# Identity matmuls into free banks at the begin of each iteration of a decoder-layer kernel

### What does this kernel compute?

```python
x = _layernorm(x + _L0_attn_ref(x, Wq, bq, Wk, bk, Wv, bv, Wo, bo))   # causal attention, 16 heads of 32
x = _layernorm(x + _L0_xattn_ref(16, 256, 512, time_decay, time_first, x, ctx_2048))  # WKV recurrence over time
x = _layernorm(x + _L0_ffn_ref(x, W_gate, W_qkv))     # top-1 gated heads: 16 query heads, one shared key and value
...
# attention: q, k, v = h @ W.T + b; scores = q k^T / sqrt(32); causal softmax; o = attn v; o @ Wo.T + bo
# recurrence: y_t = (e1 * aa + e2 * vt) / (e1 * bb + e2), with a running maximum in the exponents
# third part: gating = softmax(x @ W_gate.T); k and v of the arg-max head; causal attention of 16 q heads on them
```

### What does the change do?

A helper `keep` issues matmuls that multiply the bf16 identity by itself (128 rows of contraction, 256 columns) into a bank that holds nothing needed at that moment. Nothing reads what they write. It is called at six calls in five places of an iteration's begin: into pp, po, pp, pp, and twice into one sk bank while the next row's first scores are made, 36 matmuls per iteration in all. In the first place a wait for pp being free is moved ahead of it; `sq_a(t + 1, 0, ...)` is cut into two calls.

```diff
@@ -444,6 +444,13 @@
+            def keep(bank, count, rows=P):
+
+                for _ in range(count):
+                    T.matmul(bank[0:rows, 0:S].rearrange("p (h k) -> p h k", h=TT), ident_b[:, 0:rows],
+                             ident_b[:].unsqueeze(1).to_broadcast([P, TT, P]), start=True, stop=True,
+                             skip_group_check=True)
@@ -659,6 +666,8 @@
                 if do_a:
                     sq_a(t, 1, 0, 1)
                     sk_a(t, 0, 2)
+                    pe.wait_ge(pa_free, PA_JOBS * t + PA_V + 1)
+                    keep(pp, 6)
                     sq_a(t, 1, 2)
                     project_a(t, PA_V + 1)
                     max_a(t, 1)
@@ -666,6 +675,7 @@
                     pe.wait_ge(pa_free, values_done(t))
                     wait(pe, f_norm, NG * b)
                     wait(pe, a_norm, NG * t)
+                    keep(po, 4, HD + 1)
                     values_a(t, 0)
                 if prev:
                     y_transpose(b, 1)
@@ -676,8 +686,10 @@
                     sq_a(t, 2, 0, 1)
                     sk_a(t, 1, 2)
                     out_transpose(t, 0, a_free, A_JOBS * t + A_OT[0])
+                    keep(pp, 8)
                     sq_a(t, 2, 2)
                 if prev:
+                    keep(pp, 6)
                     x2_transpose(b)
                 if do_a:
                     values_a(t, 1)
@@ -801,7 +813,10 @@
                 if nxt:
                     wait(pe, f_max, TILES * t)
                     wait(pe, a_max, TILES * (t + 1))
-                    sq_a(t + 1, 0, 0, 1, 2)
+                    keep(sk[0], 8)
+                    sq_a(t + 1, 0, 0, 1)
+                    keep(sk[0], 4)
+                    sq_a(t + 1, 0, 2)
                 if prev:
                     turn_f(b, 3)
                 if do_a:
```

### What does the profiler show before the change?

One profiled execution on the slowest core, in us unless ns is written; L12 is line 12 of the kernel. 1 busy time (PEld: TensorE's weight loads), 2 busy tenths in 40 slices (PEclk: granted clock), 3 DMA queues, 4 the chain that ended last, 5 costly groups with the idle time before them and its releaser, 6 DMA issues.

```text
span 1821.6 us, 29982 instructions
## 1 busy us (share of the span) xinstructions
PE 1506.1 (83%) x9792; PEld 1181.8 (65%) x9792; DVE 1192.3 (65%) x2423; ACT 575.3 (32%) x1296; POOL 519.5 (29%) x701
## 2 busy tenths in 40 slices
PE   4667888889898888979798898989889897988746
PEld 4445666767676676766677676667767666776433
DVE  3346585757758585776858576685857768585754
ACT  2223242423324332332423233242323323242312
POOL 1024150422415142240504233051423305141330
PEclk8668999999899998999999998999999998999979
DMA  5223232221323222132322213232221323222010
GB/s 139 87 62 79 53 74 74 65 67 44 81 52 83 68 66 59 44 81 52 87 64 64 61 44 81 52 87 64 67 58 44 83 51 87 64 67 60 21 46 13
DMA packets 63282, 118.24 MB, mean 65 GB/s; under 512 B 14480, under 2 KB 32912, under 8 KB 63248
## 3 DMA queue, kind: packets, MB, share of 16 engines
q1 hardware_dynamic: 63248, 117.80, 25.5%
HBM read 32.81 MB, written 8.39 MB: 23 GB/s over the span
## 4 chain that ended last, share of the span: by engine, by line
PE 49%; DVE 28%; issue 11%; DMA 4%; ACT 3%; POOL 3%; SPq 1%; DVEq 1%; ACTq 0%; POOLq 0%
PE pp L399 10%; PE pp L400 9%; PE pp L401 9%; DVE neg_max L1116 4%; PE po L495 3%; DMA q_stack<-max_rows 3%; PE sq L443 3%; PE po L509 2%; PE sq L422 2%; DVE w_val L1292 2%; DVE o_tok L1141 2%; DVE w_max L1196 2%; DVE stats L1147 2%; DVE w_max L1169 2%; PE po L499 2%
## 5 line engine op out<-in xcount | busy, mean ns | idle before, releaser
L856 ACT ACTIVATE prob<-sk 128x512 f32<-128x512 f32 x384 | 215.6, 596 | 446.5 <-PE sk L422 446.3
L1116 DVE TENSOR_REDUCE neg_max<-sq 128x2 f32<-128x512 f32 (+1 forms) x384 | 249.9, 678 | 50.9 <-PE sq L422 44.7
L399 PE MATMUL pp<-xt_hi,w_hi 128*128 128x256 f32 x768 | 233.1, 303 | 30.8 <-DVE w_lo L1103 14.3
L400 PE MATMUL pp<-xt_lo,w_hi 128*128 128x256 f32 x768 | 221.4, 288 | 0.0
L401 PE MATMUL pp<-xt_hi,w_lo 128*128 128x256 f32 x768 | 220.9, 288 | 0.0
L399 PE MATMUL pp<-w_hi,xt_hi 128*128 128x512 f32 x384 | 169.5, 442 | 26.2 <-DVE w_val L1292 21.9
L399 PEld LDWEIGHTS pp<-xt_hi,w_hi 128*128 128x128 f32 x768 | 151.9, 198 | 38.8 <-issue 22.5
L1140 DVE RECIPROCAL o_rec<-po 128x8 f32<-128x8 f32 x128 | 25.9, 202 | 204.1 <-PE po L509 204.0
L400 PE MATMUL pp<-w_lo,xt_hi 128*128 128x512 f32 x384 | 159.1, 414 | 0.0
L1517 POOL TENSOR_TENSOR xt_lo<-x_raw,xt_hi 128x1024 fp32r<-128x1024 f32 x16 | 38.0, 2375 | 422.0 <-ACT xt_hi L922 422.0
L401 PE MATMUL pp<-w_hi,xt_lo 128*128 128x512 f32 x384 | 157.3, 410 | 0.0
(11 more groups left out here) (155 smaller groups left out, 3556.3 us busy)
## 6 DMA issues: line engine op xcount, KB each, us to landing
q_stack<-q_hi SPq DMA_DIRECT2D x256, 128.0 KB, 2.3
q_stack<-q_lo SPq DMA_DIRECT2D x128, 128.0 KB, 2.3
k_stack<-k_hi SPq DMA_DIRECT2D x128, 128.0 KB, 2.3
x_raw<-in_xT SPq DMA_DIRECT2D x16, 512.0 KB, 3.6
k_stack<-k_lo SPq DMA_DIRECT2D x64, 128.0 KB, 2.3
xa<-in_x SPq DMA_DIRECT2D x16, 512.0 KB, 3.5
w_val<-in_ctxT SPq DMA_DIRECT2D x64, 128.0 KB, 2.1
out_y<-xb SPq DMA_DIRECT2D x16, 512.0 KB, 2.9
```

The costliest lines, as they stand in the source:

```text
L399: T.matmul(out, lh, rh, start=(c == 0), stop=False, skip_group_check=True)
L400: T.matmul(out, lh, rl, start=False, stop=False, skip_group_check=True)
L856: A.activation(dst, sk[n % 2][:], ACT.Exp, scale=SCALE).then_inc(s_exp, 1)
L1116: V.tensor_reduce(dst, src, AX.X, ALU.max, negate=True).then_inc(s_max, 1)
```

### How long did it take before?

| | before |
|---|---|
| time, median of 3 runs | 1825.88 us (1825.39 to 1827.17) |
| profiled execution, its time | 1823.16 us |
| profiled execution, its span | 1821.6 us |
| TensorE matmul busy | 1506.1 us (83%), 9792 matmuls |
| VectorE busy | 1192.3 us (65%) |
| ScalarE busy | 575.3 us (32%) |
| GpSimd busy | 519.5 us (29%) |
| mean granted TensorE clock | 0.924 |

### Did it help?

Change in run time: -1.4%.

| | before | after |
|---|---|---|
| time, median of 4 runs each | 1825.64 us (1823.9 to 1827.17) | 1797.77 us (1796.21 to 1801.99) |
| ratio | | 0.9857, 95% interval 0.9841 to 0.9872 |
| span of the profiled execution | 1821.6 us | 1796.8 us |
| mean granted clock | 0.924 | 0.957 |
| low clock in it, of this in 14 iterations of the middle | 275.7 us, 153.6 us | 154.5 us, 20.5 us |

Faster by 1.4%, 27.9 us between the medians. Iterations are counted here from one transpose of the gate's logits to the next; "low clock" is the time at 0.50 (1.2 GHz) in the trace's record of the granted clock. The 14 iterations in the middle, from that transpose of iteration 1 to that of iteration 15, give 28.8 us, 2.06 us each.

The account below looks back on a forecast made before the run. TensorE's granted clock, falling after waits at an iteration's begin, was the only possible gain. Iterations go from 105.8 to 103.3 us, 103.8 with 0.5 paid back; times 15 about 30 us, taken as 28: 1798 us, range 1770 to 1834.

Parts of the forecast that it names:

- the place and the sign: Iteration begin, where TensorE waits 5.1, 2.3 and 0.9 us for other engines: only its granted clock can gain; faster 0.72.
- The sum: Loop iterations: from about 105.8 us to 103.8 us, 2 us saved, times 15 about 30 us, taken as 28 us.
- Two terms behind the 103.8 us: Per iteration: about 103.3 us with the clock near 0.99 to 1.00, then 0.5 us paid back for exposed fillers.
- what the last part of the clock is worth: Per iteration: 0.05 of clock is worth about 3.5 us, the rest up to 1.00 about another 1.4 us.
- the price of the fillers: Iteration begin: 36 matmuls take 4.2 us, nearly all inside waits; four ahead of the first values expose about 0.5 us.
- The rival of the prediction: Iteration begin: clock falls all the same, fillers stick out about 1 us per iteration, 1841 us; slower 0.18.

### Why was the prediction right, and where two of its terms were off?

**The main cause.** The kernel is 27.9 us faster (1825.64 to 1797.77 us) because the 36 identity matmuls per iteration (the fillers) keep TensorE busy in waits after which its clock fell before. In 14 iterations of the middle the time at the low clock (1.2 GHz instead of 2.4 GHz) goes from 153.6 to 20.5 us, and these iterations take 28.8 us less. The columns are what does it: with 8 columns instead of 256 in each of the same 36 matmuls, the mean granted clock was 0.918 instead of 0.957 and the kernel took 1827.71 us, against 1824.31 us for the kernel before in the same rounds. That agrees with the Trainium skill, "TensorE: Matmul & The Clock Gate", section "Part 1: The HAM clock gate (the "warmup" mystery)", by which the throttled state is the default and activity releases it.

**Right: the place and the sign.** The prediction read that TensorE stands still at the begin of an iteration and that nothing but the clock could bring a gain. The traces show the rest of an iteration unchanged: over the first 57 us behind the transposes of the gate's logits, an iteration before (104.1 us) and one after (103.7 us) start each of TensorE's stages within 0.06 us of one another, but for four that move by 0.15 us and are back in step at the next wait. All of the difference arises in the begin.

**The sum came out, in part by luck.** The prediction took 105.8 us for a mean iteration before, and 103.8 us after; measured are 105.82 and 103.76 us. It made 30 us of 15 such iterations, took 28 us and forecast 1798 us. The part of the 14 middle iterations is 2.06 us each, 28.8 us. Two terms behind the 103.8 us were off by about 0.5 us each and cancelled, as told below, and the 4.1 us that the ends of the program lost in the profiled execution were in no term.

**Missed: what the last part of the clock is worth.** The prediction compared an iteration of 107.6 us at a clock of 0.93 with one of 104.1 us at 0.98. It drew the line on: another 1.4 us for the way to 1.00, which gives 102.7 us without any low clock, and it took 103.3 us. Measured are 103.56 to 103.75 us where no low clock is left, about 0.5 us below the 104.1 us. The 0.98 itself came from where the window was cut, in the middle of a low stretch: the whole fast iteration has 6.8 us of low clock, a mean clock of 0.967, and the slow one 13.7 us, 0.936, so that the same straight line would have led to about 100.6 us. Low clock does not cost the same everywhere: on average 133.1 us less of it gave 28.8 us, 0.22 us for each us. The fast iterations before had 6.8 us of it at the very begin. TensorE is late there, but it runs into waits for others. These are TensorE's rows of such an iteration before: the transpose of the maxima, then the projection's first matmul at half speed, the scores sk that follow it without a wait, and the third score tile.

```profile
997.17 0.42 PE L452 MATMUL pt<-ident,neg_max 128*8 128x128 f32 x1
997.25 0.78 PE L399 MATMUL pp<-w_hi,xt_hi 128*128 128x512 f32 x1
...
1001.25 0.40 PE L473 MATMUL sk<-q_stack,k_stack 98*128 98x256 f32 x2
...
1004.89 0.50 PE L443 MATMUL sq<-k_stack,q_stack 96*128 96x256 f32 x2 [1.13 <-DVE neg_max L1116]
```

The same work after, at full clock:

```profile
877.48 0.27 PE L459 MATMUL pt<-ident,neg_max 128*8 128x128 f32 x1
...
881.71 0.51 PE L480 MATMUL sk<-q_stack,k_stack 98*128 98x256 f32 x2 [1.11 <-DMA q_stack<-max_rows]
...
885.84 0.50 PE L443 MATMUL sq<-k_stack,q_stack 96*128 96x256 f32 x2 [0.84 <-DVE neg_max L1131]
```

Counted from the transposes of the gate's logits (931.14 us before, 812.52 us after), TensorE comes to the transpose of the maxima at 66.03 before and 64.96 after, and ends the projection 2.2 us sooner (70.27 against 68.08). But the scores sk then wait 1.11 us for the maxima's rows, and the third tile starts at 73.75 against 73.32. Of the 2.2 us about 0.4 are left.

**What costs most.** It is the low clock at and behind the transposes of xb, the normalised rows. There TensorE has eight transposes, sixteen value matmuls, the transpose of the maxima and 24 projection matmuls with hardly a wait between them. Before, at the low clock:

```profile
910.68 0.56 PE L443 MATMUL sq<-k_stack,q_stack 96*128 96x256 f32 x2 [1.70 <-DVE neg_max L1116]
...
912.34 1.11 PE L525 MATMUL pw<-ident,xb 128*128 128x128 f32 x4 [0.87 <-DVE xb L1158]
913.25 1.06 PE L525 MATMUL pp<-ident,xb 128*128 128x128 f32 x4
914.24 1.07 PE L495 MATMUL po<-prob,v_a 128*33 128x256 f32 x4
...
916.95 0.38 PE L452 MATMUL pt<-ident,neg_max 128*8 128x128 f32 x1
...
920.30 0.60 PE L509 MATMUL po<-ident,o_ch 128*128 128x128 f32 x4
```

After, with the fillers in the wait ahead of them:

```profile
896.22 1.04 PE L451 MATMUL pp<-ident_b 128*128 128x256 bf16 x8
898.08 0.51 PE L443 MATMUL sq<-k_stack,q_stack 96*128 96x256 f32 x2 [0.82 <-DVE neg_max L1131]
...
898.55 0.82 PE L451 MATMUL pp<-ident_b 128*128 128x256 bf16 x6
899.75 0.65 PE L532 MATMUL pw<-ident,xb 128*128 128x128 f32 x4 [0.38 <-DVE xb L1173]
...
902.19 0.27 PE L459 MATMUL pt<-ident,neg_max 128*8 128x128 f32 x1
...
905.38 0.60 PE L516 MATMUL po<-ident,o_ch 128*128 128x128 f32 x4
```

From xb's first transpose to the later transposes of o_ch (group 1's attention values) it was 7.96 us and is 5.63 us, 2.33 us less. So most of the gain comes from 14 of the 36 fillers, the eight and six in this place (the late ones; the other 22 are the early ones): with them alone the kernel took 1803.96 us, with the other 22 alone 1822.61 us, at the same mean clock (0.943 and 0.942), against 1824.31 us for the kernel before in the same rounds. The two parts do not add up to the whole (20 and 2 us of 28). With the early ones alone the low clock fell from 153.6 to 92.2 us in the 14 iterations, but its late part grew from 58.0 to 85.3 us, so that they gave up cheap low clock and got more of the dear. With the late ones alone the 14 iterations average 104.5 us, with 3.4 to 10.2 us of low clock in each, all ahead of the late place. There too the place counts: iterations with 6.8 us in one stretch that begins ahead of the maxima's transpose took 103.91 to 104.07 us, those with 3.4 us there and 3.4 us from about the third score tile of group 1 on took 104.64 to 105.14 us. So once the late stretch is gone, the early fillers still have about 0.7 us per iteration to give (104.5 to 103.76 us).

**Missed: the price of the fillers.** The prediction took 0.5 us per iteration for the four fillers ahead of the first attention values, as they stand behind the wait that ends last there. Those four do delay the values and the transposes of w_y, by 0.3 us. But the scores that follow wait for the maxima's rows anyway, and start 3.31 us after the maxima's transpose with them and 3.30 us without them. With these four taken out the kernel took 1796.74 us, no difference (ratios to before 0.9851 and 0.9857). Nor did the six ahead of xb's transposes stick out, as at the high clock they take 0.82 us and still leave 0.38 us of the wait. The two misses cancel in the sum, and that is luck: it took 103.3 us for an iteration ahead of the fillers' price, where 103.76 us was measured with next to no price in it, and then 0.5 us of price.

**The rival of the prediction** was that the clock would fall all the same and the fillers stick out, 1841 us. It did not come: the clock held, in the 14 iterations no filler took over 0.29 us, and none of these iterations was over 104.13 us. Only in the first and the last iterations of the program did fillers fall into low stretches, where one took 0.42 us. What full-width fillers would cost in a loop whose clock falls all the same was not measured; 36 of 8 columns, which do not hold it, cost 0.2%.

**The ends of the program.** Outside the 14 iterations, the profiled execution after is 4.1 us longer (154.5 us behind them against 149.6, 189.7 us ahead of them against 190.5). In the last iterations it has one stretch of 41.0 us of low clock, where the one before has 23.9 us. That long stretch stands where TensorE waits some 13 us for the recurrence's w_y. The longer end goes with more low clock in it. Behind the 14 iterations the kernel before and those with only the late or only the early fillers have 40 us of low clock in all and take 149.6 to 149.7 us. The kernel after, the one without the four fillers and the one with 8 columns have 59.0, 55.5 and 56.0 us and take 154.5, 153.6 and 153.9 us. Why the clock is low for longer in the one group is left open.

### What carries over to other kernels?

Where TensorE waits for other engines and the granted clock is low in the stretch after it, matmuls into a free bank, issued behind the last work ahead of the wait, can hold the clock, if they have real width: here 256 columns did and 8 did not. Their worth is not read from the mean clock but from what follows the low stretch: a long run of matmuls without waits pays, one that ends in a wait for a DMA or VectorE gives most of the time back to that wait. Fillers in the cheap places alone can be worth next to nothing (about 2 us here), as the low clock may then stand in the dear place more often. The same question prices the fillers: here the four behind a wait cost nothing, as their 0.3 us were less than the next wait (0.8 us).

### What of the hardware was not expected

- The clock fell though no wait of TensorE was long: in the 14 iterations before, the longest was 2.6 us, and one of 1.70 us, ahead of the third score tile of group 2, ended 0.3 us before 6.8 us at 1.2 GHz began. Whether that wait alone or also those ahead of it let the clock fall is not shown. With eight fillers in that wait and six in the next, 1.9 us in all with their ends counted, no iteration of the 14 had that low stretch any more.
- Over most of its loop the kernel before took turns: neighbouring iterations of the same work took 104.1 and 107.5 us, with 6.8 and 13.7 us of low clock. The wait of 1.70 us ahead of group 2's third score tile stands in both kinds: in the slow iteration the clock fell behind it, in the fast one it did not. What decides it was not tested. After the change the spread is 103.56 to 104.13 us.
- Eight fillers of 256 columns took 1.04 us from the first start to the modelled end, of which 0.27 us is the length of one: 0.11 us from start to start at the high clock. By the Trainium skill, "TensorE: Matmul & The Clock Gate", section "Wait — 56ns, not 53.3ns?", it is the columns divided by 2.4 GHz and 2.5 ns more, which gives 0.109 us; the trace agrees.
